# Searching the four experts among the logits, with the softmax behind the picks

**Profile.** The page is one execution under the profiler, slowest core; times in us unless marked ns, Lnnn a source line. Parts: engine busy times, 40 slices in busy tenths (PEclk is TensorE's granted clock), DMA queues, the critical chain, the costliest instruction groups (busy, mean ns, idle before and its releaser), DMA issues.

```text
span 702.9 us, 13457 instructions
## 1 busy us (share of the span) xinstructions
PE 638.8 (91%) x4122; PEld 383.0 (54%) x4122; DVE 511.7 (73%) x1308; ACT 397.7 (57%) x973; POOL 469.5 (67%) x447
## 2 busy tenths in 40 slices
PE   4699999999999999999998999999998899986684
PEld 2355555555555555555555555555555578654451
DVE  6857787877787998787798877869877653554425
ACT  2555666656765656566564665756545144755623
POOL 6167676775666565778888679887454677766642
PEclk9889999999999999999999999999999999999999
DMA  6256444566444445641111122111019333333235
GB/s 231 86 157 224 164 151 151 168 210 207 165 150 150 155 146 169 211 147 43 43 44 48 39 51 67 47 45 43 6 42 389 105 95 106 101 92 94 83 120 213
DMA packets 55751, 87.14 MB, mean 124 GB/s; under 512 B 9985, under 2 KB 25601, under 8 KB 54529
## 3 DMA queue, kind: packets, MB, share of 16 engines
q1 hardware_dynamic: 30480, 37.77, 18.8%
q10 hardware_dynamic: 20592, 38.54, 15.1%
q0 software_dynamic: 4608, 9.97, 4.0%
HBM read 21.76 MB, written 48.76 MB: 100 GB/s over the span
## 4 chain that ended last, share of the span: by engine, by line
PE 59%; DVE 16%; SPq 8%; issue 7%; ACT 6%; DMA 3%; POOL 1%; DVEq 0%; ACTq 0%
PE psum L486 14%; PE psum L501 13%; PE psum L472 12%; SPq L429 7%; PE psum L604 4%; DVE neg_max L1239 3%; DVE x_tok L1265 3%; ACT arena L984 2%; PE psum L524 2%; PE psum L520 2%; PE psum L521 2%; DVE probsT L1247 2%; PE psum L776 1%; DMA arena<-choices 1%; DVE normed_tok L1167 1%
## 5 line engine op out<-in xcount | busy, mean ns | idle before, releaser
L984 ACT ACTIVATE arena<-psum,neg_max 128x512 f32<-128x512 f32 x256 | 173.7, 684 | 182.9 <-DVE neg_max L1239 181.0
L1239 DVE TENSOR_REDUCE neg_max<-psum 128x1 f32<-128x512 f32 x256 | 164.7, 685 | 88.4 <-PE psum L472 87.3
L486 PE MATMUL psum<-ident,arena 128*128 128x128 f32 x1024 | 141.3, 281 | 1.7 <-ACT probsT L1003 1.5
L486 PEld LDWEIGHTS psum<-ident,arena 128*128 128x128 f32 x1024 | 111.0, 142 | 49.6 <-issue 40.2
L501 PE MATMUL psum<-probsT,arena 128*64 128x512 f32 x512 | 138.0, 617 | 0.0
L1853 POOL DMA_INDIRECT choices<-headT,y_idx x80 | 78.0, 975 | 34.1 <-issue 19.8
L1761 POOL TENSOR_TENSOR qk_flat<-qk_flat,rope_sb 128x512 f32<-128x512 f32 x30 | 38.4, 1280 | 84.7 <-DMA qk_swap<-qk_flat 84.7
L1247 DVE COPY probsT<-psum 128x512 f32<-128x512 f32 x128 | 87.1, 681 | 3.0 <-PE psum L486 3.0
L1775 POOL TENSOR_TENSOR qk_lo<-qk_flat,qk_hi 128x512 fp32r<-128x512 f32 x60 | 76.9, 1282 | 4.7
L1003 ACT ACTIVATE probsT<-psum 128x512 f32<-128x512 f32 x128 | 76.2, 595 | 5.1 <-PE psum L486 5.1
L1265 DVE SCALAR_TENSOR_TENSOR x_tok<-psum,inv_sum,x_tok 128x128 f32<-128x128 f32 x256 | 71.5, 341 | 2.0 <-PE psum L604 2.0
(11 more groups left out here) (240 smaller groups left out, 1078.6 us busy)
## 6 DMA issues: line engine op xcount, KB each, us to landing
rows<-shared_sb ACTq DMA_DIRECT2D x36, 1024.0 KB, 6.2
qk_swap<-q_sin SPq DMA_DIRECT2D x120, 64.0 KB
qk_swap<-qk_flat SPq DMA_DIRECT2D x120, 64.0 KB
arena<-in_expert_w SPq DMA_DIRECT2D x4, 1536.0 KB, 13.0
arena<-choices SPq DMA_DIRECT2D x4, 1024.0 KB, 8.9
probsT<-rows SPq DMA_DIRECT2D x96, 36.0 KB
probsT<-rows SPq DMA_DIRECT2D x32, 72.0 KB
choices<-headT,y_idx POOLq DMA_INDIRECT x80
```

What stands on the lines that cost most here:

```text
L486: mm = nc.tensor.transpose(psum[:, (TURN_A, TURN_B)[a], i * P:(i + 1) * P], probs[:, 2 * (p % 2) + a, i, j * P:(j + 1) * P], ident[:])
L984: nc.scalar.activation(probs[:, 2 * (s % 2) + a, j, :], psum[:, u % SCORE_BANKS, :], ACT.Exp, bias=neg_max[:, s % 2, a, j:j + 1], accum_ou ...
L1239: nc.vector.tensor_reduce(neg_max[:, s % 2, a, j:j + 1], psum[:, u % SCORE_BANKS, :], AX_X, ALU.max, negate=True).then_inc(maxed, 1)
```

**Timings so far.**

- median of three runs: 704.91 us (702.29 to 705.9)
- the profiled execution's own time: 704.68 us
- its span: 702.9 us
- TensorE busy: 638.8 us (91%)
- VectorE busy: 511.7 us (73%)
- GpSimd busy: 469.5 us (67%)
- ScalarE busy: 397.7 us (57%)
- chain of waits: TensorE 59%, VectorE 16%, SyncE's queue 8%, ScalarE 6%, GpSimd 1%

**Computes.**

```python
logits = flat.astype(jnp.float32) @ router_w.T + router_bias
scores = jax.nn.softmax(logits, axis=-1)
topk_scores, topk_idx = jax.lax.top_k(scores, TOPK)          # TOPK = 4 of 32
topk_scores = topk_scores / jnp.clip(topk_scores.sum(axis=-1, keepdims=True), 1e-12, None)
h = jax.nn.silu(jnp.einsum('nd,ehd->neh', flat, gate_w)) * jnp.einsum('nd,ehd->neh', flat, up_w)
expert_out = jnp.einsum('neh,edh->ned', h, down_w)
sel = jnp.take_along_axis(expert_out, topk_idx[:, :, None], axis=1)
out = (sel * topk_scores[:, :, None]).sum(axis=1)
out = out + jax.nn.silu(flat @ sgate_w.T) * (flat @ sup_w.T) @ sdown_w.T
```

**Change tried.** The biased logits now go to `scores_r`, and the four experts are searched among them, with a sentinel of 3e38 in place of -1 and -2. The centring takes the maximum that the search found, so the separate maximum is gone. In the attention, the search takes the place of the softmax at step 1, the centring comes at step 2 and the exponential at step 3; the softmax is worked out behind the picks in the rank slot, and the product of picks and scores moves to the next step, with the weights. In the last batch the centring and the softmax come behind the picks, and the places, the slots, the weights and the gates of the first tile stand ahead of the third shared product (k = 2) instead of behind it.

```diff
@@ -46,6 +46,7 @@
 MID_FIRST, MID_STEP = 3, 5
 TRASH = TOP_K * BATCH * SEQ
 FILL = 2048
+NEVER = 3.0e38
 AHEAD = 7
 SCATTERS = 3
 FILLS = EXPERTS * REGION // P * ROW // FILL
@@ -942,9 +943,7 @@
             def route_exp(b):
 
                 act.wait_ge(r_centred, b + 1)
-                if b == 0:
-                    act.wait_ge(sent_set, 1)
-                nc.scalar.activation(scores_r[:, :, 0:EXPERTS], logits[:], ACT.Exp).then_inc(r_exped, 1)
+                nc.scalar.activation(logits[:], logits[:], ACT.Exp).then_inc(r_exped, 1)
 
             def last_norm(b, first):
 
@@ -1048,7 +1047,7 @@
                         for b in range(LAST_B):
                             if s == second_norm_slot(b) - 1:
                                 norm_std(1, b)
-                    if j == 0:
+                    if j == 3:
                         for b in range(LAST_B):
                             if s == logits_slot(b) + 1:
                                 route_exp(b)
@@ -1280,23 +1279,22 @@
             def each_tile(v):
                 return v.rearrange("p (a e) -> p a e", a=1).broadcast_to([P, TILES, EXPERTS])
 
-            best, total = row_stat[:, 0, :], row_stat[:, 1, :]
-            soft = scores_r[:, :, 0:EXPERTS]
+            total = row_stat[:, 1, :]
+            soft = logits[:]
 
             def route_bias(b):
 
                 if b == 0:
                     dve.wait_ge(late_consts_in, LATE_CONSTS)
                 dve.wait_ge(r_logits, b + 1)
-                positive(dve, r_exped, b)
-                nc.vector.tensor_tensor(logits[:], psum[:, MISC_1, 0:TILES * EXPERTS].rearrange("p (i e) -> p i e", i=TILES),
+                nc.vector.tensor_tensor(scores_r[:, :, 0:EXPERTS],
+                                        psum[:, MISC_1, 0:TILES * EXPERTS].rearrange("p (i e) -> p i e", i=TILES),
                                         each_tile(rbias_row[:]), ALU.add).then_inc(r_biased, 1)
 
-            def route_centre(b):
-
-                dve.wait_ge(r_biased, b + 1)
-                chain(nc.vector.tensor_reduce(best, logits[:], AX_X, ALU.max))
-                nc.vector.tensor_tensor(logits[:], logits[:], wide(best), ALU.subtract).then_inc(r_centred, 1)
+            def route_centre():
+
+                nc.vector.tensor_tensor(logits[:], scores_r[:, :, 0:EXPERTS], top8[:, :, 0:1].broadcast_to([P, TILES, EXPERTS]),
+                                        ALU.subtract).then_inc(r_centred, 1)
 
             def route_soft(b):
 
@@ -1307,26 +1305,29 @@
 
             def route_top(b):
 
+                if b == 0:
+                    dve.wait_ge(sent_set, 1)
+                dve.wait_ge(r_biased, b + 1)
                 for i in range(TILES):
                     ins = nc.vector.max(top8[:, i, :], scores_r[:, i, 0:EXPERTS])
                 chain(ins)
-                chain(nc.vector.memset(top8[:, :, TOP_K:8], -1.0))
+                chain(nc.vector.memset(top8[:, :, TOP_K:8], -NEVER))
 
             def route_mark():
 
                 for i in range(TILES):
-                    ins = nc.vector.match_replace(marked[:, i, :], top8[:, i, :], scores_r[:, i, :], -2.0)
+                    ins = nc.vector.match_replace(marked[:, i, :], top8[:, i, :], scores_r[:, i, :], NEVER)
                 chain(ins)
 
             def route_pick(b):
 
                 positive(dve, r_ranked, b)
-                nc.vector.tensor_scalar(picked[:], marked[:, :, 0:EXPERTS], -2.0, None, ALU.is_equal).then_inc(r_picked, 1)
+                nc.vector.tensor_scalar(picked[:], marked[:, :, 0:EXPERTS], NEVER, None, ALU.is_equal).then_inc(r_picked, 1)
+
+            def route_weights(b):
+
                 dve.wait_ge(r_picked, b + 1)
                 chain(nc.vector.tensor_tensor(weights_tok[:], picked[:], soft, ALU.mult))
-
-            def route_weights():
-
                 chain(nc.vector.tensor_reduce(total, weights_tok[:], AX_X, ALU.add))
                 chain(nc.vector.tensor_scalar(total, total, 1e-12, None, ALU.max))
                 chain(nc.vector.reciprocal(total, total))
@@ -1537,18 +1538,17 @@
                             norm_stats(1, b)
                         if j == 2 and s == second_norm_slot(b):
                             norm_apply(1, b)
-                        if j == 0 and s == logits_slot(b) + 1:
-                            route_centre(b)
                         if j == 1 and s == logits_slot(b) + 1:
-                            route_soft(b)
+                            route_top(b)
                         if j == 2 and s == logits_slot(b) + 1:
-                            route_top(b)
+                            route_centre()
                         if j == 0 and s == rank_slot(b):
                             route_mark()
                         if j == 1 and s == rank_slot(b):
                             route_pick(b)
+                            route_soft(b)
                         if j == 2 and s == rank_slot(b):
-                            route_weights()
+                            route_weights(b)
                         if j == 0 and s == rank_slot(b) + 1:
                             route_clear(b)
                         if j == 1 and s == rank_slot(b) + 1:
@@ -1599,18 +1599,17 @@
                 if k == 2:
                     keep_full()
                     route_bias(LAST_B)
-                    route_centre(LAST_B)
-                    route_soft(LAST_B)
                     route_top(LAST_B)
                     route_mark()
                     route_pick(LAST_B)
-                    route_weights()
-                if k == 3:
+                    route_centre()
+                    route_soft(LAST_B)
                     route_place(LAST_B)
                     route_clear(LAST_B)
                     route_slots(LAST_B)
-                if 3 <= k < 3 + TILES:
-                    last_gates(k - 3)
+                    route_weights(LAST_B)
+                if 2 <= k < 2 + TILES:
+                    last_gates(k - 2)
                 if k == 4:
                     count_tiles()
                 if k == 6:
@@ -1723,7 +1722,7 @@
             for t in range(2):
                 nc.gpsimd.tensor_copy(swap_ident.rearrange("p (h t w) -> p h t w", h=2, t=2)[:, :, t, :],
                                       by_half[:, :, 1 - t, :]).then_inc(ident_step, 1)
-            nc.gpsimd.memset(scores_r[:, :, EXPERTS:SENT], -1.0).then_inc(sent_set, 1)
+            nc.gpsimd.memset(scores_r[:, :, EXPERTS:SENT], -NEVER).then_inc(sent_set, 1)
             nc.gpsimd.memset(x_rows[:], 0.0).then_inc(rows_cleared, 1)
             nc.gpsimd.memset(zeros, 0).then_inc(zeroed, 1)
             nc.gpsimd.memset(ones_c[:], 1.0).then_inc(ones_set, 1)
```

**Effect.** The kernel now needs 0.56% more time.

| | before | after |
|---|---|---|
| median of 20 runs | 702.27 us (697.6 to 708.99) | 706.60 us (703.01 to 708.98) |
| ratio after to before | | 1.0056 (95% interval 1.0036 to 1.0075) |
| the profiled execution's own time | 704.68 us | 707.17 us |
| its span | 702.9 us | 705.4 us |
| TensorE busy | 638.8 us | 640.8 us |

The change makes the kernel slower by 3.9 us by the ratio (0.0056 x 702.27). The profiled executions differ by 2.5 us only, as the one of before was slower than its median.

A forecast was written before the change was run, and what follows sets the result against it. It took VectorE alone as the last batch's routing path until TensorE takes over, and VectorE's chain through the picks in the rank slots. 704.9 + 1.4 + 1.7 = 708.0, taken as 707.6 us for possible absorption; range 702.8 to 710.5.

The forecast's parts named there:

- Picks at 1.9 us less: Last batch's routing behind the attention: without maximum, centring and softmax ahead, the picks end near 539.0 instead of 540.9 us.
- The third product at 545.2 us: Behind the attention: the third shared product waits 6.2 us behind the picks and starts near 545.2 instead of 542.77 us.
- The fourth down product at 548.1 us: TensorE behind the last batch's routing: the fourth down product starts near 548.1 instead of 546.66 us.
- a delay of 1.2 to 1.5 us passed on by TensorE to the expert blocks: From the fourth down product on, TensorE is nearly busy and passes on a delay of 1.2 to 1.5 us.
- its down product, an up product and a turn, about 2.3 us: TensorE's queue between the third shared product and the fourth down product: about 2.3 us of work.
- The softmax in the rank slots, 1.7 us dearer: Attention of batches 0 to 2: softmax moves onto the chain through VectorE and the picks; 1.7 us in the sum.
- three operations, 0.85 us, on that chain twice or three times cost about 2 us: Rank slots of the attention: three operations of 0.85 us lengthen VectorE's chain, about 2 us in all.
- The rival, 701.5 us by GpSimd's scatters starting a microsecond earlier: Behind the routing GpSimd's scatters are the limit and start a microsecond earlier: about 701.5 us; no chance of its own.
- Its other part, ScalarE's waits for the centring in the attention: Same rival, in the attention: ScalarE's waits for the centring, 2.6 us in three batches, leave the path.

**Why the prediction was right on the outcome, and wrong in two steps.**

The kernel became slower, 706.60 us against 702.27, ratio 1.0056 (1.0036 to 1.0075). The main cause, shown: behind the attention VectorE's multiplication for the third shared product now waits for the last batch's centring, softmax, places, slots, weights and first gates. VectorE starts it 8.77 us behind the bias (its addition of the router's bias to the last batch's logits, from which the times of this stage are counted) instead of 5.73, TensorE idles 3.83 us, and its granted clock falls to 0.50. With that product put ahead of places, slots and gates again and all else of the change kept, the kernel took 700.64 us, ratio 0.9989 (0.9958 to 1.0020).

The forecast was 707.6 us from 704.9, with 702.8 to 710.5 as its range: a loss of 2.7 us. The loss by the ratio is 3.9 us. The total came near by luck: by two errors of opposite sign, and because the base of the forecast, three runs with a median of 704.91 us, lay 2.6 us above the median of the twenty. The forecast gave the most, 0.50, to a change within 0.5%; the measured ratio lies just outside, with an interval on both sides of that line.

**Picks at 1.9 us less: right.** The search without the softmax ahead of it ended 2.00 us behind the bias, forecast about 1.96, before 3.84.

**The third product at 545.2 us: nearly right.** That was 8.2 us behind the bias; it was 8.77. The wait for the ranks (0.34 us, forecast 0.3) was as forecast; centring and exponential took 0.6 us (forecast 0.7). Two VectorE operations ahead of the slots took 0.62 and 0.73 us, where they took 0.19 and 0.28, beside copies of GpSimd that now run at that moment: 0.88 us more. The weights, which had stood beside those copies, took 1.36 us instead of the 1.9 forecast.

**The fourth down product at 548.1 us, and a delay of 1.2 to 1.5 us passed on by TensorE to the expert blocks: wrong as a size.** The fourth down product is the next one that TensorE makes behind the third. The step that failed counted for the third product's work on TensorE "its down product, an up product and a turn, about 2.3 us". It took these durations from rows at full clock and never asked what TensorE would do in the gap. They took 3.79 us (544.27 to 548.06), as the clock had fallen to half, and the delay at the first expert turn (TensorE's first transposition in the expert blocks) was 3.89 us: 25.71 us from the bias instead of 21.82. With the gap filled by products whose results nobody reads, the same three stood at full clock (1.16, 1.02 and 0.27 us in place of 2.07, 1.91 and 0.42), and the delay was 1.33 us, inside the forecast. It was 1.77 us at the fourth down product (forecast 1.4), with VectorE 0.5 us later than forecast there, and TensorE made up 0.4 us on the way. The first fall of the clock cost 2.6 us (25.71 less 23.15 us from bias to first expert turn).

**A second fall was in no forecast.** At the start of the expert blocks the clock fell again, to 0.57, and the 4.27 us from the first expert turn to the first turn of the expert activations became 5.91. With the first gap filled they were 5.77, and three more filling products there brought them to 4.28. It came in the three profiled kernels that hold the product back and don't fill there, and in none of the others. What decides it is open: the pauses right at the first turns are the same 0.98, 0.65 and about 0.55 us in kernels with the fall and without it. Each kernel has one profiled execution, and some falls come and go among them with no change near: from 34 to 40 us the granted clock was 0.50 to 0.52 in five of the seven, 0.72 in the one with the third product first and 1.00 in the one with both gaps filled, though these two differ from the changed kernel only behind 530 us.

**The softmax in the rank slots, 1.7 us dearer: wrong, and of the other sign in the traces.** A rank slot is the slot of the attention in which VectorE makes the picks of an earlier batch and TensorE ranks them. The step that failed said that "three operations, 0.85 us, on that chain twice or three times cost about 2 us". The three operations did take about that long (0.81 us in the rank slot of batch 1), but the durations around them were not constants. In the rank slot of batch 1 the picks had taken 1.22 us and the weights 2.11, as they ended only with instructions of GpSimd; in the new order they took 0.31 and 0.29. TensorE's 1.77 us of waiting ahead of the ranks became 0.45, and a fall of the clock to 0.64 went. The rank slot of batch 0 did become dearer, by 0.75 us (0.25 us when the next slot had ended), as the forecast had it; that of batch 1 gained 2.6 us, and that of batch 2 nothing. Some 0.6 us went again near 449 us, far from any rank slot: four operations of a layer norm on VectorE took 2.69 us there instead of 2.11, and 1.15 in the kernel that routes only batches 0 to 2 the new way. In all, the five profiled kernels that route batches 0 to 2 the new way stood 2.0 to 2.7 us ahead at the end of the attention, and the one that routes only the last batch the new way 0.0. The Trainium skill, "SBUF — State Buffer" (Who interferes with whom), says that a VectorE instruction with two inputs in SBUF contends with a GpSimd instruction that reads SBUF, that one in a two-port mode contends with GpSimd too, and that whichever issues first blocks the other for its whole instruction. The trace agrees in the ends: in the kernel before the picks ended at 370.36 us, behind a GpSimd instruction that ended at 370.28, and the weights at 375.42 behind one that ended at 375.26. It doesn't show why the weights waited for that one, which began 0.66 us after them, so this cause is argued and not shown. The timing can't confirm the gain: with batches 0 to 2 alone routed the new way the ratio was 1.0000 (0.9969 to 1.0032). With the last batch alone routed the new way it was 1.0079 (1.0051 to 1.0108).

**The rival, 701.5 us by GpSimd's scatters starting a microsecond earlier: it did not happen.** The scatters of the last batch started 9.65 us behind the bias, before 9.76. The first expert results came so late that GpSimd stood idle for 4.88 us ahead of them. Its other part, ScalarE's waits for the centring in the attention, did go (2.6 us in three waits became none; the last batch's grew from 0.90 to 2.2 us), and lies within the attention's 2.0 us; no run tells its share.

The account of the traces, changed kernel less before: +3.9 us from the bias to the first expert turn (1.3 delay, 2.6 clock), +1.6 to the first turn of the activations (nearly all clock), -2.0 in the attention, -0.3 at the start of the kernel, -0.8 behind, that is 2.4 us, and the spans differ by 2.5.

**What to carry to other kernels.**

When work of one engine is moved ahead of what TensorE waits for, add the length of the gap that TensorE gets: here a gap of 3.83 us came with 1.3 us of delay and 2.6 us of a halved clock behind it, and with the last batch alone changed a gap of 3.49 us with 2.65 us in all. Where an operation ends just behind another engine's instruction, as here the picks and the weights, its row may hold a wait; look for such ends before taking a row as a price, as a move of the order may give or take a microsecond there. And a shorter chain to the picks was worth something (0.6 us from bias to first expert turn with the product ahead), but only with the product left where TensorE needed it, and the timing of that kernel, ratio 0.9989 (0.9958 to 1.0020), can't tell it from nothing.

**What the runs showed that was not expected.**

- Useless products in TensorE's gap paid in the traces (2.6 us, and 1.5 us more), and the timing points the same way with intervals that overlap or touch: ratio 1.0030 (1.0000 to 1.0059) with four, 1.0015 (0.9993 to 1.0037) with three more where the expert blocks start, against 1.0056 (1.0036 to 1.0075) without.
- The clock fell at the start of the expert blocks too, at pauses of 0.98, 0.65 and 0.56 us, at which it stays up in other kernels; it did so even where the first fall had been filled away.
- A VectorE operation of 0.29 us took 2.11 us at the same place (373.31 and 373.05 us) in the two profiled kernels that route batches 0 to 2 as before, and 0.29 us in the five that route them the new way. It doesn't always repeat so: in the rank slot of batch 0 the same operation took 1.10 to 1.41 us in four of those five and 0.29 in the fifth.
